# Recommendation model, forward pass: row indices loaded and computed in two parts instead of one

### What does this kernel compute?

```
x = numerical_input                                  # 2048 x 13
for w, b in bot_params: x = relu(x @ w.T + b)        # 512, 256, 128
emb = tables[t][categorical_inputs[:, t]]            # 26 tables, 12500 x 128 each
concat = [x, emb_0, ..., emb_25]                     # 27 items of 128 per sample
inter = einsum('bnd,bmd->bnm', concat, concat)
y = [x, lower triangle of inter (351), 0]            # 480 per sample
for w, b in top_params[:-1]: y = relu(y @ w.T + b)   # 1024, 1024, 512, 256
return y @ w.T + b                                   # 1
```

### What does the change do?

The indices of units 0 and 1 (26 columns) are loaded by a first transfer and computed first. The other 390 columns are loaded by a second transfer, which is issued on the same queue behind the first two loads of `raw` and the three small loads, and are computed by VectorE right behind the first part, ahead of its list of steps. Table and lane numbers are made by GpSimd and VectorE for the 13 columns of one unit, and the last VectorE operation reads them for every unit with a stride of zero. GpSimd waits for the first part before the gathers of unit 0 and for the second before those of unit 2; ScalarE and TensorE, which write and read `E`, wait for both.

```diff
--- before.py
+++ after.py
@@ -72,6 +72,7 @@
 GRAMS = UNIT // (S * GROUPS)
 FWDS = -(-HALF_ITEMS // CHUNK)
 PAIR_TILES = 3
+IDX_PARTS = [(0, 2), (2, UNITS)]
 PAIR_COLS = [[(0, 2), (2, 4), (14, 18)], [(4, 6), (6, 8), (18, 22)], [(8, 12), (22, 26)], [(12, 14)]]
 PAIR_RECTS = [r for step in PAIR_COLS for r in step]
 PAIR_SLOTS = sum((b - a) * (ITEMS - 1 - a) for a, b in PAIR_RECTS)
@@ -328,7 +329,7 @@
         Bwide = B[:].rearrange("p (a c) n -> p a (c n)", c=2)
         XS = W3[:].rearrange("p a b -> p (a b)")
 
-        idx_landed = sem("idx_landed")
+        idx_landed = [sem(f"idx_landed{i}") for i in range(2)]
         small_landed = sem("small_landed")
         raw_landed = [sem(f"raw_landed{i}") for i in range(2)]
         table_offsets = sem("table_offsets")
@@ -371,7 +372,12 @@
 
         @block.sync
         def _(sp):
-            sp.dma_start(idx_all[:], idx).then_inc(idx_landed, 16)
+            def load_indices(part):
+
+                at = slice(*(LOADS * U for U in IDX_PARTS[part]))
+                sp.dma_start(idx_all[:, at], idx[:, at]).then_inc(idx_landed[part], 16)
+
+            load_indices(0)
             loads = [(raw[0:96, 0, 0:512], bw0), (raw[0:96, 1, :], xt[0]),
                      (raw[:, 0, :], bw1), (raw[:, 1, 0:256], bw2), (raw[0:96, 0, :], xt[1])]
             loads += [(raw[:, (5 + k) % 2, :], wt0[:, k, :]) for k in range(4)]
@@ -384,6 +390,7 @@
                     sp.dma_start(biases[:], bias).then_inc(small_landed, 16)
                     sp.dma_start(w4raw[:], w4).then_inc(small_landed, 16)
                     sp.dma_start(bias4[:], b4).then_inc(small_landed, 16)
+                    load_indices(1)
             for k in range(2):
                 sp.wait_ge(w_lo, raw_number(k) - 2)
                 sp.dma_start(raw[:, k, :], wstream[k]).then_inc(raw_landed[k], 16)
@@ -411,21 +418,18 @@
         @block.gpsimd
         def _(pool):
 
-            offs, lanes = (E[:].rearrange("p n m -> p (n m)").bitcast(I32)[:, c:c + UNITS * LOADS] for c in (0, 1536))
-            offs = offs.rearrange("p (a j) -> p a j", j=LOADS)
-            pool.iota(lanes, pattern=[[0, UNITS * LOADS]], base=0, channel_multiplier=1).then_inc(table_offsets, 1)
-            pool.iota(offs[:, :, 0:LOADS - 1].rearrange("p a (k i) -> p a k i", i=CHUNK),
-                      pattern=[[0, UNITS], [RUN, QUADS], [0, CHUNK]], base=0, channel_multiplier=0
-                      ).then_inc(table_offsets, 1)
-            pool.iota(offs[:, :, LOADS - 1:LOADS], pattern=[[0, UNITS], [0, 1]],
-                      base=FULL, channel_multiplier=0).then_inc(table_offsets, 1)
+            offs, lanes = (E[:].rearrange("p n m -> p (n m)").bitcast(I32)[:, c:c + LOADS] for c in (0, 16))
+            pool.iota(lanes, pattern=[[0, LOADS]], base=0, channel_multiplier=1).then_inc(table_offsets, 1)
+            pool.iota(offs[:, 0:LOADS - 1].rearrange("p (k i) -> p k i", i=CHUNK), pattern=[[RUN, QUADS], [0, CHUNK]],
+                      base=0, channel_multiplier=0).then_inc(table_offsets, 1)
+            pool.iota(offs[:, LOADS - 1:LOADS], pattern=[[0, 1]], base=FULL, channel_multiplier=0).then_inc(table_offsets, 1)
             pool.memset(ident[:], 0.0).then_inc(consts, 1)
             pool.wait_ge(consts, 1)
             pool.affine_select(out=ident[:], in_=ident[:], compare_op=ALU.not_equal, fill=1.0, base=0,
                                pattern=[[-1, P]], channel_multiplier=1).then_inc(consts, 1)
-            pool.wait_ge(idx_ready, 1)
-
             for U in range(UNITS):
+                if U in [a for a, _ in IDX_PARTS]:
+                    pool.wait_ge(idx_ready, [a for a, _ in IDX_PARTS].index(U) + 1)
                 for k in range(CHUNKS):
                     if U > 1:
                         pool.wait_ge(tp_done, TP_AT["chunk", U - 2, k])
@@ -558,6 +562,8 @@
                                        ).then_inc(block_emptied, 1)
                 elif kind == "chunk":
                     U, k = a
+                    if k == 0 and U == 0:
+                        act.wait_ge(idx_ready, len(IDX_PARTS))
                     if k == 0 and U > 1:
                         act.wait_ge(gp_done, GRAMS * (U - 1))
                     act.wait_ge(tp_done, TP_AT[st])
@@ -664,26 +670,27 @@
 
 
 
-            n_idx = UNITS * LOADS
             scratch = E[:].rearrange("p n m -> p (n m)")
-            offs, lanes = (scratch[:, c:c + n_idx].bitcast(I32) for c in (0, 1536))
-            wrap, clamped = scratch[:, 512:512 + n_idx], scratch[:, 1024:1024 + n_idx]
-            by_unit = lanes.rearrange("p (a j) -> p a j", j=LOADS)
+            offs, lanes = (scratch[:, c:c + LOADS].bitcast(I32) for c in (0, 16))
             dve.wait_ge(table_offsets, 3)
-            dve.tensor_scalar(by_unit[:, :, 0:LOADS - 1], by_unit[:, :, 0:LOADS - 1], RUN - 1, None, ALU.bitwise_and
-                              ).then_inc(idx_step, 1)
-            dve.tensor_scalar(by_unit[:, :, LOADS - 1:LOADS], by_unit[:, :, LOADS - 1:LOADS], TABLES - FULL - 1, None,
+            dve.tensor_scalar(lanes[:, 0:LOADS - 1], lanes[:, 0:LOADS - 1], RUN - 1, None, ALU.bitwise_and).then_inc(idx_step, 1)
+            dve.tensor_scalar(lanes[:, LOADS - 1:LOADS], lanes[:, LOADS - 1:LOADS], TABLES - FULL - 1, None,
                               ALU.bitwise_and).then_inc(idx_step, 1)
             dve.wait_ge(idx_step, 2)
             dve.tensor_tensor(offs, lanes, offs, ALU.add).then_inc(idx_step, 1)
-            dve.wait_ge(idx_landed, 16)
-            dve.tensor_scalar(wrap, idx_all[:], 0.0, float(VOCAB), ALU.is_lt, ALU.mult).then_inc(idx_step, 1)
-            dve.wait_ge(idx_step, 4)
-            dve.tensor_tensor(clamped, wrap, idx_all[:], ALU.add).then_inc(idx_step, 1)
-            dve.wait_ge(idx_step, 5)
-            dve.tensor_scalar(clamped, clamped, 0.0, float(VOCAB - 1), ALU.max, ALU.min).then_inc(idx_step, 1)
-            dve.wait_ge(idx_step, 6)
-            dve.scalar_tensor_tensor(idx_all[:], offs, float(VOCAB), clamped, ALU.mult, ALU.add).then_inc(idx_ready, 1)
+            for part, (a, b) in enumerate(IDX_PARTS):
+                at, done = slice(LOADS * a, LOADS * b), 3 * (part + 1)
+                wrap, clamped = (scratch[:, c + LOADS * a:c + LOADS * b] for c in (512, 1024))
+                dve.wait_ge(idx_landed[part], 16)
+                dve.tensor_scalar(wrap, idx_all[:, at], 0.0, float(VOCAB), ALU.is_lt, ALU.mult).then_inc(idx_step, 1)
+                dve.wait_ge(idx_step, done + 1)
+                dve.tensor_tensor(clamped, wrap, idx_all[:, at], ALU.add).then_inc(idx_step, 1)
+                dve.wait_ge(idx_step, done + 2)
+                dve.tensor_scalar(clamped, clamped, 0.0, float(VOCAB - 1), ALU.max, ALU.min).then_inc(idx_step, 1)
+                dve.wait_ge(idx_step, done + 3)
+                dve.scalar_tensor_tensor(idx_all[:, at].rearrange("p (a j) -> p a j", j=LOADS),
+                                         offs.unsqueeze(1).broadcast_to([P, b - a, LOADS]), float(VOCAB),
+                                         clamped.rearrange("p (a j) -> p a j", j=LOADS), ALU.mult, ALU.add).then_inc(idx_ready, 1)
             dve.wait_ge(small_landed, 48)
             run(dve, step)
 
@@ -796,7 +803,7 @@
                     U, h = a
                     if U == 0 and h == 0:
                         pe.wait_ge(pads, 2)
-                        pe.wait_ge(idx_ready, 1)
+                        pe.wait_ge(idx_ready, len(IDX_PARTS))
                     if h == 0:
                         pe.wait_ge(tp_act, TP_A[TP_AT["chunk", U, CHUNKS - 1]])
                         pe.wait_ge(item0, U + 1)
```

### Where does the old version spend its time?

One profiled execution on the slowest core, in us unless ns is written; L12 is line 12 of the kernel. 1 busy time (PEld: TensorE's weight loads), 2 busy tenths in 40 slices (PEclk: granted clock), 3 DMA queues, 4 the chain that ended last, 5 costly groups with the idle time before them and its releaser, 6 DMA issues.

```text
span 618.8 us, 18643 instructions
## 1 busy us (share of the span) xinstructions
PE 578.2 (93%) x8168; PEld 538.7 (87%) x8168; DVE 254.6 (41%) x621; ACT 218.4 (35%) x468; POOL 399.3 (65%) x425
## 2 busy tenths in 40 slices
PE   1888759979999999999999999999999999999997
PEld 0566549978899999999899989998999999998996
DVE  5463623645443344323542344334432353334323
ACT  4695623433332224222432143223422252213211
POOL 6777777777777777777777777777777777200000
PEclk9997958999999999999999999999999999999999
DMA  4453682499828992699449962998179935872490
GB/s 127 133 157 94 204 341 53 149 374 381 323 59 309 335 323 67 228 311 350 142 148 332 333 220 72 326 319 316 53 260 330 337 103 191 308 275 119 164 368 15
DMA packets 30724, 139.94 MB, mean 226 GB/s; under 512 B 8851, under 2 KB 9107, under 8 KB 18355
## 3 DMA queue, kind: packets, MB, share of 16 engines
q1 hardware_dynamic: 17332, 111.46, 49.6%
q0 software_dynamic: 13312, 27.29, 15.3%
HBM read 126.12 MB, written 12.59 MB: 224 GB/s over the span
## 4 chain that ended last, share of the span: by engine, by line
PE 78%; POOL 10%; DMA 4%; issue 4%; DVE 2%; ACT 1%; ACTq 0%; POOLq 0%
PE mp L705 23%; PE mp L706 20%; PE mp L707 20%; POOL G L435 9%; PE gp L809 7%; PE tp L793 6%; DMA G<-tables,idx_all 3%; PE tp L821 2%; PE tp L832 1%; DMA raw<-wstream 1%; ACT staged L517 1%; DVE B L604 1%; DVE B L589 1%; DVE Wring L589 0%; POOL E L417 0%
## 5 line engine op out<-in xcount | busy, mean ns | idle before, releaser
L435 POOL DMA_INDIRECT G<-tables,idx_all x416 | 396.6, 953 | 130.1 <-issue 120.1
L517 ACT ACTIVATE staged<-mp,biases 128x256 f32<-128x256 f32 (+1 forms) x200 | 95.2, 476 | 298.9 <-PE mp L707 283.2
L604 DVE CAST B<-staged 128x256 fp32r<-128x256 f32 x80 | 34.0, 425 | 154.9 <-ACT staged L517 154.5
L604 DVE CAST A<-staged 128x256 fp32r<-128x256 f32 x96 | 40.8, 425 | 113.1 <-ACT staged L517 113.0
L565 ACT ACTIVATE E<-tp 128x512 f32<-128x512 f32 (+1 forms) x128 | 66.6, 521 | 56.2 <-PE tp L793 56.1
L705 PE MATMUL mp<-B,W 128*128 128x256 f32 (+2 forms) x272 | 82.2, 302 | 2.8 <-DVE B L589 2.0
L793 PE MATMUL tp<-ident,G 128*128 128x128 f32 x416 | 69.4, 281 | 10.8 <-DMA G<-tables,idx_all 10.1
L706 PE MATMUL mp<-B,W 128*128 128x256 f32 (+2 forms) x272 | 76.9, 283 | 0.0
L707 PE MATMUL mp<-B,W 128*128 128x256 f32 (+2 forms) x272 | 76.8, 282 | 0.0
L705 PE MATMUL mp<-A 128*128 128x256 f32 x256 | 76.0, 297 | 0.0
L705 PE MATMUL mp<-A,Wring 128*128 128x256 f32 x256 | 76.0, 297 | 0.0
(11 more groups left out here) (84 smaller groups left out, 1108.1 us busy)
## 6 DMA issues: line engine op xcount, KB each, us to landing
Wring<-w_split SPq DMA_DIRECT2D x42, 1024.0 KB
A<-w_split SPq DMA_DIRECT2D x42, 1024.0 KB
G<-tables,idx_all POOLq DMA_INDIRECT x416
raw<-wstream SPq DMA_DIRECT2D x12, 512.0 KB, 6.5
w_split<-Wring SPq DMA_DIRECT2D x6, 1024.0 KB
w_split<-A SPq DMA_DIRECT2D x6, 1024.0 KB, 9.2
raw<-wt SPq DMA_DIRECT2D x5, 512.0 KB, 3.8
raw<-xt SPq DMA_DIRECT2D x2, 384.0 KB, 4.3
```

Source lines behind the costliest of these rows:

```text
L435: pool.indirect_dma_start(loaded(U, j), None, tables, bass.IndirectOffsetOnAxis(idx_all[:, at:at + 1], 0)).then_inc(gathered[U % 2][k], 16)
L517: last = act.activation(staged[:, (ns - 1) % 2, 0:w], mp[:, mp_bank(st), 0:w], ACT.Relu, bias=biases[:, col:col + 1])
L604: dve.tensor_copy(hi[:, 0:w], whole).then_inc(h_hi, 1)
```

### How long did it take before?

| | |
|---|---|
| time before, median of 3 | 622.02 us (621.67 to 623.11) |
| the profiled execution's own time | 620.55 us |
| its span in the profile | 618.8 us |
| busy: PE / PEld / DVE / ACT / POOL | 93% / 87% / 41% / 35% / 65% |
| share of the chain that ended last | PE 78%, POOL 10%, DMA 4%, issue 4%, DVE 2%, ACT 1% |
| mean granted TensorE clock | 0.977 |

### What was predicted before the run?

The prediction took GpSimd's gathers to bound the kernel up to about 127 us and TensorE behind that. Its only counted term, the earlier first gather, gave -2.0 us: 620.0 us, range 618.0 to 622.0 us.

### Did it help?

The kernel now needs 0.54% less time.

| | before | after |
|---|---|---|
| median of 8 runs each | 622.71 us (621.67 to 625.27) | 619.72 us (617.03 to 620.72) |
| ratio after / before, 95% interval | | 0.9946 [0.9925, 0.9966] |
| the profiled execution's own time | 620.55 us | 619.62 us |
| its span | 618.8 us | 617.8 us |
| mean granted TensorE clock in it | 0.977 | 0.986 |

The kernel is faster by 0.54%, 3.4 us by the ratio and 3.0 us by the medians. So sizes are taken from the ratios, and the traces are used for where the time went.

A forecast was written before the change was run, and what follows sets the result against it.

The forecast's parts named there:

- Paced by the gathers up to about 127 us, by TensorE from there: Whole kernel: GpSimd's gathers set the pace until a unit 6 landing at 126.66 us; from 128 us TensorE is nearly always busy.
- The first gather 2.0 us earlier: Kernel's head: the first gather starts at about 4.2 instead of 6.20 us, shifting all back-to-back gathers; -2.0 us.
- The landing of the first 26 columns: Kernel's head: the first indices land no later than 3.89 us, by estimate near 3.4 us.
- The four small operations: VectorE's index computation for 26 columns: about 0.1 to 0.15 us each, about 0.55 us together.
- The first split 1.2 us later, and TensorE's slack holds it: VectorE's first split, at 7.05 us before, comes about 1.2 us later; TensorE's waits for gathers before 50 us absorb it.
- The granted clock may add or take a microsecond: Kernel's head: TensorE's granted clock, where it falls after waits, may change the time by a microsecond either way.

### Why was the prediction right?

The forecast was 620.0 us (618.0 to 622.0) and faster; measured were 619.72 us and a ratio of 0.9946 [0.9925, 0.9966].

**The main cause: the whole stream of gathers starts 2.55 us earlier (3.65 instead of 6.20 us), and TensorE, which waits for gathers until about 141 us (143 us before), follows it.** The prediction named this mechanism, and four kernels bear it out. With the first gather put back to 6.17 us, and all else of the change kept, the kernel took 0.9992 [0.9973, 1.001] of the time before: the gain is gone. With the first gather put back to 8.56 us the ratio was 1.0029, 5.2 us over the changed kernel for 4.9 us of start. Set against each other, these ratios are good to about 2 us. A delay of 2.04 us put into the stream at 103 us took 2.3 us of the gain away, while the same delay at 202 us took nothing (0.9944).

**"Paced by the gathers up to about 127 us, by TensorE from there."** The two stages are there, but the border was read one unit too early. It was taken from a view of the chain that ended last, which stopped at 125 us and so had the landing at 126.66 us as its last line. Followed further, the chain leaves the gathers at 143.26 us, and TensorE waits for gathers of unit 7 before 138.19 us (2.05 us) and before 143.30 us (0.49 us). The sum did not depend on it, since the earlier start moves these gathers as well. There is a trap in telling the stages apart: GpSimd issues gathers back to back, one in 1.25 us, until 360 us in the changed kernel, so that its own row looks equally tight at 100 and at 200 us. What tells them apart is whether TensorE still waits, and how long behind its issue a chunk is used: 5.1 to 9.3 us where TensorE waited, 15 us and more at units 12 and 13 of the changed kernel.

**"The first gather 2.0 us earlier."** It was 2.55 us, and two terms were off. The landing of the first 26 columns was put near 3.4 us and came at 2.53 us, 1.78 us behind its issue. The trace of before had a better bound than the 3.89 us used: there all 416 columns landed 2.5 us behind an issue at 0.75 us, at about 3.25 us. The four small operations were put at 0.55 us together, from a subtraction of 2 columns (0.15 us), and took 0.84 us, 0.18 to 0.19 us each and about 0.22 us from start to start. The two errors partly cancel: 0.9 us too late and 0.3 us too cheap.

The Trainium skill, "VectorE: DVE Perf Modes", in its section on the TRN2 errata gives (N + 151) / 0.96 ns for a float32 tensor-tensor addition of N columns. An estimate by it is 184 ns for 26 columns and 591 ns for 416; the traces show 0.19 and 0.59 us, so they agree. Cutting the columns by 16 cuts this operation only by 3.

The Trainium skill, "DMA: Bandwidth & Descriptors", in its section on the anatomy of one DMA gives about 2.0 us plus bytes over 436 GB/s for GpSimd's queue. An estimate by that page is 2.03 us for the 13 KB of the first part and 2.49 us for the 213 KB of all; these two loads went over the sync queue, where the traces show 1.78 and 2.5 us.

**"The first split 1.2 us later, and TensorE's slack holds it."** The size was right (8.20 instead of 7.05 us, and the first matmul at 10.56 instead of 9.52 us). The reason given was not: TensorE was said to wait for gathers several times before 50 us, and the trace of before has one such wait, of 3.06 us at 48.82 us. It was enough. With the second part computed behind the first two splits instead, the first split came at 6.58 us, TensorE waited 2.57 us for the gather of unit 2 and started it at 46.64 us; in the changed kernel it came there without a wait at 46.78 us. The ratios were 0.9937 [0.9913, 0.996] and 0.9946. A cost of the later split is therefore not seen. Comparing these two ratios leaves room for some 2 us of it; with the gathers at their old start the later split cost at most 0.6 us.

**"The granted clock may add or take a microsecond."** The changed kernel's runs did have a higher mean granted clock (0.980 to 0.986, against 0.973 to 0.983 in the runs of before beside the later kernels), and in its trace TensorE spent 17.1 instead of 27.3 us of the head at 1.2 GHz. With the first gather put back to 6.17 us the clock went back too (0.975 to 0.982), so that run alone does not tell the two apart. The gain does not need the clock, though: the kernel with the second part behind the splits had the clock of before (0.975 to 0.981, 27.3 us at 1.2 GHz) and the same gain. Whether the clock adds a part of it in the changed kernel is not shown.

**What was luck, and what stays open.** The forecast of the time is closer than that of the gain. The gain was put at 2.0 us and measured at 3.4 us; the time still came within 0.3 us of the forecast, in part because the kernel before took 622.71 us beside the changed one and not the 622.02 us from which the 2.0 us were taken off. The measured 3.4 us are also more than the 2.55 us of the earlier start. The interval reaches from 2.1 to 4.7 us, so that the surplus may be chance; no run here separates it.

The small tables without the two parts moved the start by 0.49 us and the time by 1.1 us [interval 0 to 2.2 us]. So most of the start (2.06 of 2.55 us) comes from the first two units having indices of their own, which needs the small tables too: with the old ones the numbers were ready only at 3.97 us.

### What carries over to other kernels?

Where a long stream of equal issues starts behind some preparation, and something waits for that stream, time taken from in front of its first issue comes back at the end (here 4.9 us of start were 5.2 us of time, good to about 2 us); prepare what the first issues need, and the rest behind them. A stream that issues back to back is not by that alone what limits the kernel: look for the last wait for its results, and at how long behind their issue they are used. When an operation is cut to a sixteenth of its columns, price it by the fixed part that rows of small operations show.

### What did the runs show of the hardware?

- Back-to-back indirect transfers of 128 rows keep GpSimd at one in 1.25 us (0.95 us busy and 0.30 us between). Where TensorE waited for a chunk, it could start it 5.1 to 9.3 us behind the issue of the chunk's last gather in the kernels before and changed, and 2.6 to 3.0 us behind it in unit 2 of the kernel whose gathers waited for both parts.
- GpSimd's table pattern of 384 columns in three dimensions took 1.3 us each in the first 10 us and 1.08 us at 103 and 202 us; a plain count over 416 columns took 0.47 us, and over 13 columns 0.14 us.
- 10 us less at the lower TensorE clock in the head brought nothing that these runs can resolve.
